# Side work of TensorE moved to other steps of a cross-attention kernel, two VectorE operations merged, gamma and beta loaded later

## What was changed

SIDE, HIGH and the other step tables get new steps; HIGH names the offset of the batch, so that the second half of Q is split in the next iteration. GpSimd and SyncE follow the new order. Gamma and beta are loaded in iteration 1, not ahead of the loop. The query mask is taken inside the multiplication by the reciprocal, and the halving of the mean inside the last operation of the normalisation.

```diff
@@ -47,13 +47,13 @@
 
 
 
-SIDE = {0: ("VS", 0), 1: ("M", 1), 2: ("K", 0), 4: ("O", 0), 5: ("Q", 0), 7: ("V", 0), 8: ("V", 1), 9: ("V", 2),
-        10: ("O", 1), 11: ("M", 0), 12: ("V", 3), 13: ("O", 2), 14: ("KM", 0), 15: ("K", 1), 17: ("Q", 1), 18: ("O", 3)}
-HIGH = {3: ("K", 0), 6: ("Q", 0), 16: ("K", 1), 18: ("Q", 1)}
-MASK_STEP = 12
-X_STEP = 16
-NORM = {2: 0, 3: 1, 5: 2, 6: 3, 7: 4, 8: 5, 11: 6}
-Y_STEPS = (12, 13, 14, 15)
+SIDE = {1: ("M", 1), 2: ("K", 0), 3: ("O", 0), 4: ("V", 0), 6: ("VS", 0), 7: ("V", 1), 8: ("O", 1), 9: ("V", 2),
+        11: ("M", 0), 12: ("Q", 0), 13: ("O", 2), 14: ("V", 3), 16: ("KM", 0), 17: ("K", 1), 18: ("O", 3), 19: ("Q", 1)}
+HIGH = {0: ("Q", 1, 0), 3: ("K", 0, 1), 13: ("Q", 0, 1), 18: ("K", 1, 1)}
+MASK_STEP = 14
+X_STEP = 15
+NORM = {1: 0, 2: 1, 4: 2, 5: 3, 6: 4, 7: 5, 11: 6}
+Y_STEPS = (14, 15, 17, 19)
 PV_AFTER = {2: 0, 4: 1, 0: 2}
 PV_STEPS = 3
 PV_STEP_OF = (0, 0, 1, 1, 2)
@@ -168,15 +168,14 @@
 
         probs = sb("probs", [P, 2 * GROUP_STEPS, S], F32)
         oT = [sb(f"oT{i}", [P, S], F32) for i in range(2)]
-        x_total = sb("x_total", [P, NT], F32)
-        query_mask = [sb(f"query_mask{i}", [P, NT], F32) for i in range(2)]
+        x_total = [sb(f"x_total{i}", [P, NT], F32) for i in range(2)]
         recip = sb("recip", [P, NT, 4], F32)
         factor = [sb(f"factor{i}", [P, NT, 4], F32) for i in range(2)]
         uniform = sb("uniform", [P, NT], F32)
         base = sb("base", [P, NT, D], F32)
         acc = [sb(f"acc{i}", [P, NT, D], F32) for i in range(2)]
         stats = sb("stats", [P, NT, 6], F32)
-        mean = sb("mean", [P, NT], F32)
+        two_means = sb("two_means", [P, NT], F32)
         gap = sb("gap", [P, NT], F32)
         squares = sb("squares", [P, NT], F32)
         half_sq = sb("half_sq", [P, NT], F32)
@@ -346,7 +345,6 @@
             stack_half("Q", 0, 1)
             load_x(0)
             fix_rows(sp, 1)
-            load("G", (gamma_sb[:], gamma.partition_broadcast(P)), (beta_sb[:], beta.partition_broadcast(P)))
             for t in range(B + 1):
                 b = t + 1
                 if t >= 1:
@@ -356,15 +354,17 @@
                 if b < B:
                     stack_half("K", b, 0)
                     load_x(b)
-                    stack_half("Q", b, 0)
+                if t == 1:
+                    load("G", (gamma_sb[:], gamma.partition_broadcast(P)), (beta_sb[:], beta.partition_broadcast(P)))
                 if t < B:
                     stack_maxima(t, 0)
                 if b < B:
+                    stack_half("Q", b, 0)
                     write_mask(b)
                     stack_mask(b, 0)
+                    stack_mask(b, 1)
                     if b + 1 < B:
                         load_ctx(b + 1)
-                    stack_mask(b, 1)
                     stack_half("K", b, 1)
                     if b + 1 < B:
                         load_xT(b + 1)
@@ -475,28 +475,27 @@
             low("Q", 0, 1)
             for t in range(B + 1):
                 b = t + 1
+                if 1 <= t < B:
+                    low("Q", t, 1)
                 if b < B:
                     low("K", b, 0)
                 if t >= 1:
                     addend(t - 1)
                     residual(t - 1, 0)
+                    residual(t - 1, 1)
                 if b < B:
                     low("Q", b, 0)
                 if t >= 1:
-                    residual(t - 1, 1)
+                    residual(t - 1, 2)
                 if b < B:
                     value_sum(b)
+                    low("K", b, 1)
                 if t >= 1:
-                    residual(t - 1, 2)
+                    residual(t - 1, 3)
                 if b < B:
-                    low("K", b, 1)
                     values(b)
                 if t >= 2:
                     leave(t - 2)
-                if b < B:
-                    low("Q", b, 1)
-                if t >= 1:
-                    residual(t - 1, 3)
             pool.wait_ge(out_done, (B - 1) * 16)
 
         @block.scalar
@@ -591,13 +590,13 @@
                             copy_output(b, j // GROUP_STEPS - 1)
                     if j == 0 and t >= 1:
                         copy_output(t - 1, GROUPS - 1)
+                    if m in Y_STEPS and t >= 2:
+                        scale_rows(t - 2, Y_STEPS.index(m))
+                    if m in HIGH and 1 <= t + HIGH[m][2] < B:
+                        high(HIGH[m][0], t + HIGH[m][2], HIGH[m][1])
                     job, b = side_of(t, m)
                     if job and job[0] != "O":
                         evacuate(job, b)
-                    if m in HIGH and t + 1 < B:
-                        high(HIGH[m][0], t + 1, HIGH[m][1])
-                    if m in Y_STEPS and t >= 2:
-                        scale_rows(t - 2, Y_STEPS.index(m))
             for q in range(NT):
                 scale_rows(B - 1, q)
 
@@ -665,8 +664,7 @@
 
             def query_masks(b):
                 dve.wait_ge(x_in[b % 2], (b // 2 + 1) * 16)
-                steps.done(v.tensor_reduce(x_total[:], x_sb[b % 2][:], AX.X, ALU.add))
-                v.tensor_scalar(query_mask[b % 2][:], x_total[:], 0.0, None, ALU.not_equal).then_inc(query_ready, 1)
+                v.tensor_reduce(x_total[b % 2][:], x_sb[b % 2][:], AX.X, ALU.add).then_inc(query_ready, 1)
 
             def output_group(b, i):
                 view = ps_side[:].rearrange("p (q h c) -> p q h c", h=4, c=VC)
@@ -679,8 +677,9 @@
                     dve.wait_ge(y_ready, (b - 1) * NT)
                 r = factor[0] if i == 0 else factor[1]
                 steps.done(v.reciprocal(recip[:], view[:, :, :, DH]))
-                v.tensor_tensor(r[:], recip[:], query_mask[b % 2][:].unsqueeze(2).to_broadcast([P, NT, 4]),
-                                ALU.mult).then_inc(factor_ready, 1)
+
+                v.scalar_tensor_tensor(out=r[:], in0=x_total[b % 2][:].unsqueeze(2).to_broadcast([P, NT, 4]), scalar=0.0,
+                                       in1=recip[:], op0=ALU.not_equal, op1=ALU.mult).then_inc(factor_ready, 1)
                 dve.wait_ge(factor_ready, n)
                 v.tensor_tensor(acc[b % 2][:, :, 64 * i:64 * i + 64].rearrange("p n (h d) -> p n h d", d=DH),
                                 view[:, :, :, 0:DH], r[:].unsqueeze(3).to_broadcast([P, NT, 4, DH]),
@@ -697,10 +696,9 @@
                     steps.wait()
                     if b >= 1:
                         dve.wait_ge(y_ready, b * NT)
-                    steps.add(v.tensor_tensor(mean[:], mean_e, mean_o, ALU.add))
+                    steps.add(v.tensor_tensor(two_means[:], mean_e, mean_o, ALU.add))
                     steps.add(v.tensor_tensor(squares[:], sq_e, sq_o, ALU.add))
                     steps.done(v.tensor_tensor(gap[:], mean_e, mean_o, ALU.subtract))
-                    steps.add(v.tensor_scalar(mean[:], mean[:], 0.5, None, ALU.mult))
                     steps.add(v.tensor_tensor(gap[:], gap[:], gap[:], ALU.mult))
                 elif step == 3:
                     steps.wait()
@@ -719,7 +717,7 @@
                     steps.wait()
                     steps.done(v.tensor_scalar(std_eps[:], root[:], (D - 1.0) ** -0.5, EPS, ALU.mult, ALU.add))
                     steps.done(v.reciprocal(rstd[:], std_eps[:]))
-                    v.scalar_tensor_tensor(out=shift[:], in0=mean[:], scalar=-1.0, in1=rstd[:],
+                    v.scalar_tensor_tensor(out=shift[:], in0=two_means[:], scalar=-0.5, in1=rstd[:],
                                            op0=ALU.mult, op1=ALU.mult).then_inc(norm_ready, 1)
 
             low("K", 0, 0)
```

## What the kernel has to compute

```python
Q = relu(queries @ Wq.T + bq); K = relu(keys @ Wk.T + bk); V = relu(values @ Wv.T + bv)
scores = einsum('bhqd,bhkd->bhqk', Qh, Kh) / sqrt(dh)
scores = where(key_mask == 0, NEG, scores)      # key_mask: the key row's sum is not zero
scores = where(causal == 0, NEG, scores)
attn = softmax(scores) * query_mask             # query_mask: the query row's sum is not zero
out = einsum('bhqk,bhkd->bhqd', attn, Vh) + queries
mean = out.mean(-1); std = std(out, ddof=1)
return gamma * (out - mean) / (std + EPS) + beta
```

## Baseline

| | before |
|---|---|
| median of 3 runs | 446.08 us (445.98 to 448.35) |
| the profiled execution | 445.59 us, span 443.9 us |
| TensorE busy | 373.5 us, 84% |
| VectorE busy | 314.8 us, 71% |
| ScalarE busy | 253.0 us, 57% |
| GpSimd busy | 215.9 us, 49% |
| TensorE busy from 196 to 242 us | 44.07 us |
| VectorE's idle time before its block maxima, ended by TensorE | 71.6 us |
| same side job of TensorE in two consecutive iterations (V, tile 3) | starts at 197.90 and 245.16 us |

### Its profile

The page is one execution under the profiler, slowest core; times in us unless marked ns, Lnnn a source line. Parts: engine busy times, 40 slices in busy tenths (PEclk is TensorE's granted clock), DMA queues, the critical chain, the costliest instruction groups (busy, mean ns, idle before and its releaser), DMA issues.

```text
span 443.9 us, 9687 instructions
## 1 busy us (share of the span) xinstructions
PE 373.5 (84%) x3752; PEld 201.1 (45%) x3752; DVE 314.8 (71%) x619; ACT 253.0 (57%) x349; POOL 215.9 (49%) x179
## 2 busy tenths in 40 slices
PE   2939829999999999999999999999999987878730
PEld 1514414555455545564446545554556444444310
DVE  0226915657788868986888688886898699886616
ACT  0422125666665676667656776676656765667731
POOL 8541333335615377706952675457562774052360
PEclk9978977999999999999999999999999999999985
DMA  6357354260425024521444043503460022001002
GB/s 192 91 178 197 99 145 164 96 172 5 141 95 188 15 88 145 183 71 53 166 143 125 6 168 136 178 5 129 149 186 24 33 97 70 6 3 50 0 15 81
DMA packets 28941, 45.34 MB, mean 102 GB/s; under 512 B 4288, under 2 KB 11104, under 8 KB 28896
## 3 DMA queue, kind: packets, MB, share of 16 engines
q1 hardware_dynamic: 26984, 39.88, 28.3%
q0 software_dynamic: 1008, 3.67, 2.4%
q10 hardware_dynamic: 904, 1.18, 1.2%
HBM read 14.03 MB, written 4.21 MB: 41 GB/s over the span
## 4 chain that ended last, share of the span: by engine, by line
PE 60%; ACT 14%; SPq 9%; issue 6%; DVE 5%; POOL 3%; ACTq 1%; DMA 1%; DVEq 0%; POOLq 0%
PE ps_o L871 14%; PE ps_side L781 11%; PE ps_t L840 10%; ACT probs L512 10%; PE ps_s L818 8%; PE ps_side L774 6%; SPq L306 5%; PE ps_s L848 3%; PE ps_side L796 3%; PE ps_t L848 3%; ACT oT L519 2%; DVE block_max L642 2%; SPq L263 2%; ACTq L263 1%; SPq L277 1%
## 5 line engine op out<-in xcount | busy, mean ns | idle before, releaser
L642 DVE TENSOR_REDUCE block_max<-ps_s 128x8 f32<-128x1024 f32 x160 | 193.9, 1220 | 72.5 <-PE ps_s L848 71.6
L512 ACT ACTIVATE probs<-ps_t 128x1024 f32<-128x1024 f32 x150 | 153.6, 1024 | 81.2 <-PE ps_t L848 79.7
L871 PE MATMUL ps_o<-probs,v_op 128*32 128x512 f32 (+3 forms) x1024 | 89.7, 445 | 5.2 <-ACT probs L512 5.2
L818 PE MATMUL ps_s<-stack_K,stack_Q 53*128 53x384 f32 (+3 forms) x512 | 81.4, 377 | 12.5 <-issue 7.7
L840 PE MATMUL ps_t<-stack_Q,stack_K 55*128 55x384 f32 (+2 forms) x480 | 70.1, 350 | 23.8 <-ACT probs L512 14.6
L818 PEld LDWEIGHTS ps_s<-stack_K,stack_Q 53*128 53x128 f32 x512 | 41.6, 189 | 70.8 <-issue 50.7
L460 POOL TENSOR_TENSOR acc<-acc,base 128x256 f32<-128x256 f32 x32 | 23.3, 730 | 73.6 <-DVE acc L685 72.5
L840 PEld LDWEIGHTS ps_t<-stack_Q,stack_K 55*128 55x128 f32 x480 | 39.5, 188 | 41.6 <-ACT probs L512 32.7
L419 POOL TENSOR_TENSOR parts_k<-proj_k,parts_k 128x512 fp32r<-128x512 f32 x14 | 17.8, 1273 | 71.4 <-ACT parts_k L537 71.4
L848 PE MATMUL ps_s<-triangle,select 64*128 64x128 bf16 (+1 forms) x680 | 45.9, 214 | 0.0
L781 PE MATMUL ps_side<-ctxT_sb,wk_sb 128*128 128x512 f32 x60 | 33.1, 679 | 9.2 <-POOL triangle L409 8.6
(11 more groups left out here) (103 smaller groups left out, 463.0 us busy)
## 6 DMA issues: line engine op xcount, KB each, us to landing
stack_K<-parts_k SPq DMA_DIRECT2D x96, 128.0 KB, 2.9
stack_Q<-parts_q SPq DMA_DIRECT2D x96, 128.0 KB, 2.9
ctxT_sb<-in_ctxT SPq DMA_DIRECT2D x8, 512.0 KB, 3.5
x_sb<-in_x SPq DMA_DIRECT2D x8, 512.0 KB, 4.0
xT_sb<-in_xT SPq DMA_DIRECT2D x7, 512.0 KB, 4.1
out<-y POOLq DMA_DIRECT2D x7, 512.0 KB, 3.4
xT_sb<-in_xT ACTq DMA_DIRECT2D x1, 512.0 KB, 4.7
stack_K<-scratch_mask SPq DMA_DIRECT2D x32, 8.0 KB
```

Source lines behind the costliest of these rows:

```text
L512: nc.scalar.activation(probs[:, slot:slot + 2, :], t_banks(b, j)[:], ACT.Exp, scale=SCALE).then_inc(p_ready, 1)
L642: v.tensor_reduce(dst, ps_s[n % 2][:].rearrange("p b (c k) -> p (b c) k", k=P), AX.X, ALU.max)\
L818: mm(banks[:, s, c:c + w], q_s[rows, pair, tile * P:(tile + 1) * P], k_s[rows, pair, 0:w], start=(k == 0), stop=False, skip_group_check=True)
L871: last = mm(ps_o[r * VC:(r + 1) * VC, S - w:S], v_op[b % 2][:, tile, 4 * group + r, :], probs[:, slot, c:c + w], start=(tile == 0), stop=( ...
```

## On the chip

New time over old: 1.0137, so slower.

The changed kernel takes 453.14 us against 446.31 for the kernel before: a ratio of 1.0137 with a 95% interval of 1.0101 to 1.0172. It is slower by 1.4%, where 429 us was forecast. One of its four executions, at 461.74 us, was in a slower state and is left out of the ratio.

The account below looks back on a forecast made before the run. TensorE, busy for 84% of the span, was taken to bound the kernel; 446.1 - 8 (start) - 8.5 (steady iterations) - 0.5 (merged operations), with zero for the end, gave 429 us, range 423 to 438.

Parts of the forecast that it names:

- The steady iterations: Steady iterations of 47.26 us: TensorE's waits for the exponentials, 1.41 us together, would go; six iterations give 8.5 us.
- The short step: Steady iterations: TensorE waits for the exponentials at steps following a short one, 0.30, 0.28 and 0.83 us, counted as winnable.
- The start: First iteration: row maxima land about 7 us earlier, cutting TensorE's 7.42 us wait and low clock; 8 of 10.2 us credited.
- The end: Last residual moves ahead, normalising starts about 3 us sooner, but output's transfer is issued about 3.6 us later: counted zero.
- The merged operations: Two VectorE operations merged away: 0.5 us gain, since VectorE mostly waits for TensorE.
- The way to end slower that was named: Seven batch starts: key mask and second half of Q late, 3 us each plus clock loss, about 452 us; slower: 0.04.

## Review

### Why the prediction was wrong

**The main cause.** The new tables put VectorE's reading of the output and GpSimd's low parts of K and Q into the same steps (outputs at steps 3, 8, 13, 18; splits of K and Q at 3, 13, 18). VectorE's small multiplication of the reciprocals by the query mask, 0.17 us alone, is then held until GpSimd's 1.27 us instruction ends and takes 1.11 us. Until it is done the output stays in the only side bank, and TensorE's next side job, now one step behind with nothing between, waits 1.05 us, three times in a steady iteration (the fourth, behind an output that is not held, waits 0.34). These waits sum to 20.6 us; the trace of the kernel before shows none. With the reciprocals kept in PSUM, so that the multiplication has one input in SBUF, it took 0.17 us beside the same GpSimd instruction, the waits fell to 1.8 us and the time from 453.14 to 441.46 us; the same edit under the old tables moved the time by 0.7 us only, from 445.41 to 444.75.

The second part hangs on where GpSimd's new order ran its scaling of the output: beside VectorE's maxima, whose last operation it held (2.25 us for an operation of 0.19). With the reciprocals in PSUM this hold stayed, and TensorE's longest wait in a steady iteration, 1.24 us, came behind two operations of the normalisation, held by GpSimd's next instructions (1.72 and 2.26 us instead of 0.15). With the scaling moved as well, all these waits were gone from the iteration and the time was 434.72 us; moved alone it gained nothing (456.50 us). Whether the second hold follows from the first was not separated.

The Trainium skill has the rule ("SBUF — State Buffer", section "SBUF: two separate sides"): VectorE and GpSimd share a pair of SBUF ports as an exclusive lock held for a whole instruction, and a VectorE operation needs it when it runs in a two-port mode, or when it has two SBUF inputs while the GpSimd operation reads SBUF. The traces agree: the multiplication with two SBUF inputs ended 0.02 us behind GpSimd's instruction, and with one of them in PSUM it was not held.

**The steady iterations: the step that failed.** The prediction summed TensorE's three waits for the exponentials, 1.41 us per iteration, and took 8.5 us off for six iterations, as no step would be short of work while the exponentials run. Those waits are gone. What failed is that this was taken as the whole effect of the tables on an iteration: new waits were put at nothing, apart from a named risk at the batch starts, and it was not asked what reads the side bank, and when. The six iterations took 49.00 us on average, against 47.24 before and 45.8 by the forecast; with both holds taken away they take 45.97. The term left out is thus worth some 3.0 us per iteration, or 18 us in all, about twice the gain that was counted.

That the counted gain came out in size once the holds were gone (one iteration of 45.90 us, against 47.27 under the old tables with the same reciprocals, or 1.37 us) is in part luck. A new wait of 0.54 us for VectorE stands in that iteration, and TensorE's busy time in it fell from 45.35 to 44.66 us; neither was in the sum.

**The short step was not all waste.** The kernel before had the same hold, once in each of six iterations, in front of a step without side work; there it was GpSimd's scaling of the output that held. This was in the trace of the kernel before, at the 0.83 us wait that the prediction counted as loss (all engines):

```profile
213.85 2.36 POOL L466 TENSOR_TENSOR y<-y,gamma_sb 128x1024 f32<-128x1024 f32 x1
...
214.81 1.43 DVE L682 TENSOR_TENSOR factor<-recip,query_mask 128x16 f32<-128x16 f32 x1
...
216.28 0.42 DVE L685 TENSOR_TENSOR acc<-ps_side,factor 128x256 f32<-128x256 f32 x1
```

The side bank was not wanted again until 218.13 us, so the hold cost next to nothing: with the factor freed under the old tables the time fell by those 0.7 us. In the new table a side job stands there.

**The start: overrated.** In the first iteration TensorE waited 7.42 us for the row maxima and then ran at a low clock. Of the 10.2 us that this was put at, 8 were credited, and 4.4 came (the first transposes of the second half's maxima start at 74.22 instead of 78.61). The maxima were issued 4.7 us earlier and not 7, because the six K transfers ahead of them took 8.27 us to issue instead of 3.81. TensorE went on 3.6 us earlier (59.82 instead of 63.44), after a wait of 5.20 us, and at the same low clock as before. With gamma and beta moved alone, and nothing else of SyncE's order changed, these six took 9.03 us, so the new order is not what slows them. What does was not tried.

**The end: zero was right, its reason only in part.** It was counted as zero, because normalising would start 3 us sooner but the last scaling must wait for the transfer of the previous output. From the last transposes of the output to the last scaling took 10.80 us before (426.95 to 437.75) and 10.89 after (434.50 to 445.39). Normalising did start 3.2 us sooner, but took 7.81 us instead of 5.13: two of its operations, 0.15 to 0.17 us before, took 0.85 and 2.23, each ending with an instruction of GpSimd's scaling, which now ran beside them. The wait for the transfer itself cost 0.66 us.

**The merged operations: too small to tell.** 0.5 us were counted; with late gamma and beta they gave 1.1 us (446.51 to 445.41). The iteration stayed as it was (47.25 us against 47.26), and the first transposes of the second half's maxima came 0.75 us sooner (77.86 instead of 78.61), so the gain may all be the start's. VectorE's busy time would have promised more, but the hold behind GpSimd moved to the next operation.

**The way to end slower that was named did not happen.** It was that the key mask or the second half of Q would not be in place when the next scores need them, 3 us at each of seven batch starts. No wait of TensorE for the key mask or for the second half of Q appears at the batch starts.

### What to carry to other kernels

A step with spare time may be what hides another engine's delay: before filling it, follow the buffer that the new job needs back to who reads it, and ask what that reader can be held by. Compare the shortest and the mean time of VectorE's small operations: where they differ much (174 and 703 ns here), look whether the long ones end together with an instruction of GpSimd. Such a hold is shown as busy time, so no list of waits names it. It is safer to change the operation so that it is not held (here, by one input in PSUM) than only to move the step: both moves tried alone here met the next GpSimd instruction.

### What the runs showed that was not expected

When a held operation is merged away, the hold passes to its successor: the halving of the mean took 2019 ns on average before, and in the changed kernel the squaring behind it, formerly 151 ns, takes 2274:

```profile
L702 DVE TENSOR_TENSOR gap<-gap 128x4 f32<-128x4 f32 x8 | 18.2, 2274 | 0.3
```

An operation of VectorE can also be held by a GpSimd instruction that starts after it: with the low parts one step later the multiplication by the query mask started at 221.91 us during GpSimd's 0.82 us issuing of a transfer, a GpSimd subtraction started at 222.21, and the multiplication ended at 223.52 with that. And issuing the same six K transfers took 3.81 us in one kernel and 8.27 in the other, so removing the 4.75 us of issuing gamma and beta ahead of them brought their end forward by next to nothing (55.15 us before, 54.24 after). The long issues belong to the time and not to the transfer: the two between 46 and 52 us were gamma and beta before (2.58 and 2.17 us) and the first two K transfers after (3.10 and 2.56), and the K transfers that follow take 0.6 us each in both. Why issuing is slow at that time stays open.
